# VectorE's state loop on all 750 columns, one state after the other, in place of two halves in turn

## The chip, the cores and the metric

The kernel runs on one core of a Trainium2 chip. The metric is the device time of one execution, in microseconds (us); the median of three runs is compared. PE is TensorE (PEld its weight loads), DVE is VectorE, ACT is ScalarE, POOL is GpSimd, and SP is the engine that issues most of the DMAs.

## The reference

One layer of an audio tower for a batch of 8 sequences. Two input frames are joined into one token (375 tokens of 256 channels), normalised and projected. Then comes a state-space mixer, added to its input:

```python
proj = x @ W_in.T
u, delta, BC = jnp.split(proj, 3, axis=-1)
u = conv(u) + conv_b;  delta = softplus(delta)
def step(h, xt):                      # over the tokens, for 32 states n
    h = h * jnp.exp(d_t[:, :, None] * A_T[None]) + b_t[:, None, :] * u_t[:, :, None]
    y = jnp.einsum('bdn,bn->bd', h, c_t)
out = (y + u * D_param) @ W_out.T
```

Last comes a feed-forward part with 8 experts, each 256 to 1024 to 256, whose outputs are weighted by a gate and summed. All is float32.

## The kernel before

The 256 channels lie on 128 partitions as two halves `h` (`DH = 2`), the 375 tokens along the free axis, so one state `n` of one sequence (`batch` in the code, `b` = 0 to 7) is 2 x 375 = 750 columns. The recurrence over the tokens is one instruction, a scan along the free axis. Its first decay of each half is kept at zero, so each half starts from nothing.

For each state, ACT writes the decay factors (`decays`, L730, one exponential per half, three buffers `DR`); SP loads a row of b and a row of c from DRAM to all partitions (`brow`, `crow`, two buffers each, in `row`); DVE multiplies the b row by `u` (`drive`, L1021), scans (`scan`, L1027) and multiplies the result by the c row (`weigh`, L1037) into `hs` (four buffers); POOL adds `hs` to `y` (L1170). `u` and the driven state live in PSUM (tile V). There is one driven state only: a drive overwrites what the weighing before it has read.

Every engine has a program of its own, written out in the order in which it is to run, and semaphores tie them. PE runs the experts of sequence f in 64 steps (`first`, L546, and `second`, L560) and, at given steps, small jobs ("chores") for sequence f+1 and f+2: turning the normalised input (`turn_x`, L382, at steps 13, 24 and 35), the projections, and, at step 59, the output projection of the mixer. ACT writes the decays of state n at step `n*56//32 - 1`, and POOL adds state n at step `n*56//32 + 2`, each in the same program as its work for the experts (ACT L753 and L755, POOL L1182). So ACT and POOL go at PE's pace, and DVE runs down its 32 states as its inputs come.

Between the instructions of its states DVE does other work of a sequence: for the one ahead `stats`, `moments`, `variance` and `normalise` (on x at states 2, 6, 9, 12, 16, 19, on h at states 14 to 25), for the one behind `residual_rows`, `rows_low`, `gate_sum` and `gate_rows` (states 0 to 5), and `y_begin` (state 0).

Sequence 0 runs its states while the weights are split into high and low parts, before any expert can start; I call that the setup (up to about 250 us). The last sequence has none ahead of it.

Of the kernel before, what the change touches and what calls it, by code (L numbers as in the profile page):

```python
# [8 lines left out]
ALU = mybir.AluOpType  # L9
# [103 lines left out]
def build(nc, x, tok_w, tok_b, chan, win, wout, bg, w1, w2, b2, out):  # L113
    with ExitStack() as ctx:
# [185 lines left out]
        def _(sp):  # L300
# [17 lines left out]
            def row(b, par, g, n):  # L318

                if n >= 2 or not (isinstance(b, int) and b == 0):  # L320
                    sp.wait_ge(S["weighed" if g else "driven"], 2 * (NS * b + n - 1))
                dst = (crow if g else brow)[:, n % 2, :]
                sp.dma_start(dst, bcd[par, g * NS + n].partition_broadcast(128)).then_inc(
                    row_in[g][n % 2], 16)
# [307 lines left out]
        def _(act):  # L632
# [85 lines left out]
            def decays(b, s):  # L718

                for n in range(NS):  # L720
                    if s == max(at_state(n) - 1, 0):
                        if n == 0:
                            if isinstance(b, int) and b == 0:
                                act.wait_ge(S["a_ready_neg"], 1)
                                act.wait_ge(S["a_cleared"], 1)
                            act.wait_ge(S["delta_ready"], b + 1)
                        for h in range(DH):
                            if n >= DR or not (isinstance(b, int) and b == 0):
                                act.wait_ge(S["scan_done"], 2 * (NS * b + n - DR) + h + 1)
                            fn(decay[:, n % DR, h, 1:T], dl[:, h, 1:T], ACT.Exp,  # L730
                               scale=a_s[:, h, n:n + 1]).then_inc(S["decay_ready"], 1)

            def mixer(b, s, more, par):
                behind(b, s, par)
# [143 lines left out]
        def _(dve):  # L878
# [64 lines left out]
            def boundary(b):  # L943

                dve.wait_ge(S["sp_ready"], b + 1)
                if not (isinstance(b, int) and b == 0):
                    dve.wait_ge(S["decay_ready"], 2 * NS * b)
                v.scalar_tensor_tensor(out=dl[:, :, :], in0=dx[:, :, :], scalar=0.0, in1=sp_s[:, :, :],  # L948
                                       op0=ALU.max, op1=ALU.add).then_inc(S["delta_ready"], 1)
                dve.wait_ge(S["u_padded"], DH * (b + 1))  # L950
                if isinstance(b, int) and b == 0:
                    dve.wait_ge(S["pad_zeroed"], 1)
                for k in range(KC):
                    for h in range(DH):
                        if k == 0:
                            tap = v.tensor_scalar(u[:, h, :], up0[h][:, 0:T], cw_s[:, h, 0:1], cb_s[:, h:h + 1],
                                                  ALU.mult, ALU.add)
                        else:
                            dve.wait_ge(S["tap_done"], KC * DH * b + DH * (k - 1) + h + 1)
                            tap = v.scalar_tensor_tensor(out=u[:, h, :], in0=up0[h][:, k:k + T],  # L960
                                                         scalar=cw_s[:, h, k:k + 1], in1=u[:, h, :],
                                                         op0=ALU.mult, op1=ALU.add)
                        tap.then_inc(S["tap_done"], 1)
# [46 lines left out]
                v.tensor_tensor(gsc[:, :, :], gw[:, :, :], dsc[0:P, :].unsqueeze(1).broadcast_to([P, NT, E]),  # L1010
                                ALU.mult).then_inc(S["gsc_ready"], 1)

            def drive(b, n, h):

                if h == 0:
                    dve.wait_ge(row_in[0][n % 2], 16 * (NS // 2 * b + n // 2 + 1))
                if n == 0:
                    dve.wait_ge(S["tap_done"], KC * DH * b + DH * (KC - 1) + h + 1)
                if n > 0 or not (isinstance(b, int) and b == 0):
                    dve.wait_ge(S["weighed"], 2 * (NS * b + n - 1) + h + 1)  # L1020
                v.tensor_tensor(drv[:, h, :], brow[:, n % 2, :], u[:, h, :], ALU.mult).then_inc(S["driven"], 1)  # L1021

            def scan(b, n, h):

                dve.wait_ge(S["driven"], 2 * (NS * b + n) + h + 1)
                dve.wait_ge(S["decay_ready"], 2 * (NS * b + n) + h + 1)
                v.tensor_tensor_scan(drv[:, h, :], decay[:, n % DR, h, :], drv[:, h, :], 0.0, ALU.mult,  # L1027
                                     ALU.add).then_inc(S["scan_done"], 1)

            def weigh(b, n, h):  # L1030

                if h == 0:
                    dve.wait_ge(row_in[1][n % 2], 16 * (NS // 2 * b + n // 2 + 1))
                    if n >= SL or not (isinstance(b, int) and b == 0):
                        dve.wait_ge(S["y_added"], NS * b + n - SL + 1)
                dve.wait_ge(S["scan_done"], 2 * (NS * b + n) + h + 1)
                v.tensor_tensor(hs[:, n % SL, h, :], crow[:, n % 2, :], drv[:, h, :], ALU.mult).then_inc(S["weighed"], 1)  # L1037

            def y_begin(b):

# [13 lines left out]
            def batch(b, par, more, after):  # L1054

                if after:
                    residual(b - 1)
                drive(b, 0, 0)
                for n in range(NS):
                    if n > 0:  # L1060
                        weigh(b, n - 1, 1)
                    for j in range(NT):
                        if more and n == X_STATS[j] + 1:
                            variance(b + 1, j, 0)
                        if more and n == H_STATS[j] + 1:
                            variance(b + 1, j, 1)
                    scan(b, n, 0)
                    drive(b, n, 1)
                    for j in range(NT):
                        if more and n == X_ROWS[j]:  # L1070
                            normalise(b + 1, j, 0)
                        if more and n == H_ROWS[j]:
                            normalise(b + 1, j, 1)
                    weigh(b, n, 0)
                    if n == 0:
                        y_begin(b)
                    if after and n == GATE_SUM:
                        gate_sum(b - 1)
                    for j in range(NT):
                        if more and n == X_STATS[j]:  # L1080
                            stats(b + 1, j, 0)
                        if more and n == H_STATS[j]:
                            stats(b + 1, j, 1)
                    scan(b, n, 1)
                    for j in range(NT):
                        if more and n == X_STATS[j]:
                            moments(b + 1, j, 0)
# [5 lines left out]
                        rows_low(b - 1, 1 - par)  # L1093
                    if after and n == GATE_ROWS:
                        gate_rows(b - 1)
                    if n < NS - 1:
                        drive(b, n + 1, 0)
                    for t in BY_VECTOR:
                        if isinstance(b, int) and b == 0 and n == (at_tensor(t) + TO_HIGH) * NS // STATE_STEPS + 1:
                            weight_low(t)  # L1100
                weigh(b, NS - 1, 1)
                if more:
                    boundary(b + 1)

# [34 lines left out]
        def _(pool):  # L1139
# [17 lines left out]
            def mixer(b, s, more):  # L1157
# [4 lines left out]
                        ahead_power(b + 1, j, 1)  # L1162
                for n in range(NS):
                    if s == at_state(n) + 2:
                        pool.wait_ge(S["weighed"], 2 * (NS * b + n + 1))
                        if n == 0:
                            pool.wait_ge(S["y_start"], b + 1)
                        else:
                            pool.wait_ge(S["y_added"], NS * b + n)
                        g.tensor_tensor(y[:, :, :], y[:, :, :], hs[:, n % SL, :, :], ALU.add).then_inc(S["y_added"], 1)  # L1170
# [154 lines left out]
```

## Time and profile before

| | |
|---|---|
| runs | 1446.97, 1445.77, 1442.06 us; median 1445.77 us |
| profiled execution | 1446.67 us, span 1444.9 us |
| mean granted clock of TensorE | 0.926 |
| busy in the span | PE 85%, DVE 76%, ACT 77%, POOL 77% |
| DVE instructions | 1958, of them 512 drives, 512 scans, 512 weighings |

The span is what the trace covers; the profiled execution is 1.8 us longer than its span and 0.9 us longer than the median. Times in the trace count from the start of the span. A duration is that of one instruction from its start to its end; where two instructions of one engine overlap, the start of the second lies before the end of the first. In brackets behind an instruction stands how long its engine was idle before it, and who released it.

### The profile page before, as it was taken

The numbers are of one execution on the slowest core, as the hardware profiler recorded it, in microseconds if no ns is written. First come the engines' busy times: TensorE is split into PE (matmuls) and PEld (weight loads), VectorE is DVE, ScalarE is ACT, GpSimd is POOL, SyncE is SP. The second block draws the span as 40 slices with busy tenths as digits, with TensorE's granted clock in tenths as the row PEclk, the third lists the DMA queues.
The fourth block names the chain that finished last, engine by engine and source line by source line (L and its number), as shares of the span: only waits on it lengthen the run. The fifth ranks groups of instructions, "written<-read, shape, count | busy, mean of one in ns | idle before, by whom it ended". The sixth has DMA issues, their size and how long they took to land. (4 is left out here: it accounts for less than half of the span.)

```text
span 1444.9 us, 27670 instructions
## 1 busy us (share of the span) xinstructions
PE 1233.9 (85%) x8580; PEld 894.0 (62%) x8580; DVE 1092.1 (76%) x1958; ACT 1109.0 (77%) x2048; POOL 1112.9 (77%) x1098
## 2 busy tenths in 40 slices
PE   5203253999999999999999999999999999999997
PEld 3102122777766777767677776777767776777775
DVE  2789868998699969996999789986999698930000
ACT  2777753888778878887888888787888788976665
POOL 0577764888789878997799878987898798965654
PEclk9555555999999999999999999999999999999999
DMA  7274522434144414342344224441434144400000
GB/s 243 66 233 146 180 56 59 106 100 101 38 113 98 111 34 108 105 107 51 82 123 102 77 58 112 106 100 38 116 99 102 35 110 101 110 4 12 2 1 11
DMA packets 92815, 128.42 MB, mean 89 GB/s; under 512 B 9211, under 2 KB 87356, under 8 KB 92660
## 3 DMA queue, kind: packets, MB, share of 16 engines
q1 hardware_dynamic: 86100, 116.09, 31.4%
q10 hardware_dynamic: 6560, 10.49, 2.2%
q8 instruction: 70, 1.15, 0.3%
q14 instruction: 85, 0.70, 0.2%
HBM read 122.70 MB, written 3.84 MB: 88 GB/s over the span
## 5 line engine op out<-in xcount | busy, mean ns | idle before, releaser
L1182 POOL TENSOR_TENSOR fa<-fa 128x375 f16<-128x375 f32 x512 | 448.4, 884 | 171.4 <-ACT fa L755 171.1
L560 PE MATMUL O<-w_hi,fa 128*128 128x256 f16 x3072 | 576.1, 273 | 1.6 <-POOL fa L1182 1.6
L1027 DVE TENSOR_TENSOR_SCAN V<-decay,V 128x375 f32<-128x375 f32 x512 | 476.8, 931 | 74.4 <-ACT decay L730 74.4
L1170 POOL TENSOR_TENSOR y<-y,hs 128x750 f32<-128x750 f32 x256 | 426.5, 1666 | 79.1 <-DVE hs L1037 73.0
L753 ACT ACTIVATE fa<-Z,hb_s,zs 128x375 f32<-128x375 f32 x512 | 342.5, 669 | 139.2 <-PE Z L546 127.8
L560 PE MATMUL O<-w_lo,fa 128*128 128x256 f16 x1536 | 418.9, 273 | 0.0
L755 ACT ACTIVATE fa<-Z,hb_s,zs 128x375 f16<-128x375 f32 x512 | 343.2, 670 | 2.7 <-PE O L560 2.7
L560 PEld LDWEIGHTS O<-w_hi,fa 128*128 128x128 f16 x3072 | 300.9, 98 | 62.9 <-POOL fa L1182 4.1
L730 ACT ACTIVATE decay<-dl,chan_s 128x374 f32<-128x374 f32 x512 | 281.9, 609 | 0.9 <-DVE dl L948 0.7
L1037 DVE TENSOR_TENSOR hs<-crow,V 128x375 f32<-128x375 f32 x512 | 273.3, 534 | 0.3
L1021 DVE TENSOR_TENSOR V<-brow,V 128x375 f32<-128x375 f32 x512 | 269.1, 526 | 5.0 <-DMA brow<-bc_kept 4.7
L546 PE MATMUL Z<-x2a,w_hi 128*128 128x375 f16 x1024 | 251.4, 328 | 16.1 <-ACT fa L755 14.1
L546 PE MATMUL Z<-fa,w_hi 128*128 128x375 f16 x1024 | 246.6, 323 | 4.3 <-ACT fa L755 2.4
L560 PEld LDWEIGHTS O<-w_lo,fa 128*128 128x128 f16 x1536 | 149.7, 97 | 39.8 <-issue 0.2
L546 PE MATMUL Z<-x2a,w_lo 128*128 128x375 f16 x512 | 167.8, 328 | 0.0
L546 PE MATMUL Z<-fa,w_lo 128*128 128x375 f16 x512 | 165.3, 323 | 0.0
L546 PEld LDWEIGHTS Z<-x2a,w_hi 128*128 128x128 f16 x1024 | 100.4, 100 | 69.8 <-ACT fa L755 18.0
L1193 POOL TENSOR_TENSOR fa<-fa 125x256 f32<-125x256 f32 x192 | 139.5, 755 | 2.3 <-ACT fa L764 2.3
L546 PEld LDWEIGHTS Z<-fa,w_hi 128*128 128x128 f16 x1024 | 99.4, 98 | 54.9 <-issue 7.9
L764 ACT ACTIVATE fa<-O,gcur 125x256 f32<-125x256 f32 x192 | 77.1, 485 | 2.7 <-PE O L560 2.7
L529 PE MATMUL O<-ssq,fa 128*128 128x1 f32 x32 | 8.9, 347 | 81.5 <-ACT w_hi L783 81.5
L546 PEld LDWEIGHTS Z<-x2a,w_lo 128*128 128x128 f16 x512 | 50.3, 98 | 33.4 <-issue 2.3
(161 smaller groups left out, 992.5 us busy)
## 6 DMA issues: line engine op xcount, KB each, us to landing
brow<-bc_kept SPq DMA_DIRECT2D x256, 187.5 KB, 3.1
crow<-bc_kept SPq DMA_DIRECT2D x256, 187.5 KB, 3.0
x_tok<-in_x SPq DMA_DIRECT2D x22, 250.0 KB
fa<-in_w ACTq DMA_DIRECT2D x4, 1024.0 KB, 5.9
w_hi<-in_w ACTq DMA_DIRECT2D x3, 1024.0 KB, 6.3
w_lo<-in_w ACTq DMA_DIRECT2D x3, 1024.0 KB, 7.9
out<-fa SPq DMA_DIRECT2D x8, 375.0 KB
w_hi<-in_w SPq DMA_DIRECT2D x2, 1024.0 KB, 10.1
```

The source lines that it names most:

```text
L546: last = mm(Z[:, s % ZR, 0:T], w1p[wp][:, e, k, j * 128:(j + 1) * 128], x2[par][xp][:, k, :], start=(n == 1), stop=(n == 3 * DH))
L560: last = mm(O[:, b, cols], hp[hq][:, s % HR, t * P:t * P + 128], w2p[wp][:, e, j, :], start=(j == 0 and n == 0 and t != 1), stop=(j == HJ ...
L730: fn(decay[:, n % DR, h, 1:T], dl[:, h, 1:T], ACT.Exp, scale=a_s[:, h, n:n + 1]).then_inc(S["decay_ready"], 1)
L753: fn(h32[:, s % HR, :], Z[:, s % ZR, 0:T], ACT.Relu, **args)
L755: fn(hp[0][:, s % HR, 0:T], Z[:, s % ZR, 0:T], ACT.Relu, **args).then_inc(S["relu_done"], 1)
L764: fn(tmp[:, t, :], O[0:P, b, cols], ACT.Copy, scale=gcur[:, t, e:e + 1]).then_inc(S["evac_done"], 1)
L1021: v.tensor_tensor(drv[:, h, :], brow[:, n % 2, :], u[:, h, :], ALU.mult).then_inc(S["driven"], 1)
L1027: v.tensor_tensor_scan(drv[:, h, :], decay[:, n % DR, h, :], drv[:, h, :], 0.0, ALU.mult, ALU.add).then_inc(S["scan_done"], 1)
L1037: v.tensor_tensor(hs[:, n % SL, h, :], crow[:, n % 2, :], drv[:, h, :], ALU.mult).then_inc(S["weighed"], 1)
L1170: g.tensor_tensor(y[:, :, :], y[:, :, :], hs[:, n % SL, :, :], ALU.add).then_inc(S["y_added"], 1)
L1182: g.tensor_tensor(hp[1][:, s % HR, 0:T], h32[:, s % HR, :], hp[0][:, s % HR, 0:T], ALU.subtract).then_inc(S["lo_done"], 1)
L1193: g.tensor_tensor(acc[:, t, :], acc[:, t, :], tmp[:, t, :], ALU.add).then_inc(S["acc_done"], 1)
```

## The change

Drive, scan and weigh take both halves in one instruction of 750 columns. The rows of b and c are read twice by a broadcast. Before, DVE alternated the halves: scan half 0, drive half 1, weigh half 0, scan half 1, drive half 0 of the next state, weigh half 1. After, it is drive, scan, weigh of one state, and then the next; each waits for the one just before it. The semaphores `driven`, `scan_done`, `weighed` and `decay_ready` count states in place of halves. ACT still computes the decays in two instructions, but waits for the whole scan three states back and signals only behind the second.

The other work of DVE is placed anew: `variance`, `stats` and `gate_sum` between drive and scan; `y_begin`, `normalise`, `moments`, `residual_rows`, `rows_low`, `gate_rows` and `weight_low` between scan and weigh.

```diff
 def row(b, par, g, n):                                  # SP
-    sp.wait_ge(S["weighed" if g else "driven"], 2 * (NS * b + n - 1))
+    sp.wait_ge(S["weighed" if g else "driven"], NS * b + n - 1)
...
 def decays(b, s):                                       # ACT
+    if n >= DR or not (isinstance(b, int) and b == 0):
+        act.wait_ge(S["scan_done"], NS * b + n - DR + 1)
     for h in range(DH):
-        if n >= DR or not (isinstance(b, int) and b == 0):
-            act.wait_ge(S["scan_done"], 2 * (NS * b + n - DR) + h + 1)
-        fn(decay[:, n % DR, h, 1:T], dl[:, h, 1:T], ACT.Exp,
-           scale=a_s[:, h, n:n + 1]).then_inc(S["decay_ready"], 1)
+        last = fn(decay[:, n % DR, h, 1:T], dl[:, h, 1:T], ACT.Exp, scale=a_s[:, h, n:n + 1])
+    last.then_inc(S["decay_ready"], 1)
...
+def drive(b, n):                                        # DVE
+    dve.wait_ge(row_in[0][n % 2], 16 * (NS // 2 * b + n // 2 + 1))
+    if n == 0:
+        dve.wait_ge(S["tap_done"], KC * DH * (b + 1))
+    if n > 0 or not (isinstance(b, int) and b == 0):
+        dve.wait_ge(S["weighed"], NS * b + n)
+    v.tensor_tensor(drv, brow[:, n % 2, :].unsqueeze(1).broadcast_to([128, DH, T]), u,
+                    ALU.mult).then_inc(S["driven"], 1)
+def scan(b, n):
+    dve.wait_ge(S["driven"], NS * b + n + 1)
+    dve.wait_ge(S["decay_ready"], NS * b + n + 1)
+    states = flat[:, DH * T:2 * DH * T]
+    v.tensor_tensor_scan(states, decay[:, n % DR, :, :].rearrange("p h t -> p (h t)"), states, 0.0,
+                         ALU.mult, ALU.add).then_inc(S["scan_done"], 1)
+def weigh(b, n):
+    dve.wait_ge(row_in[1][n % 2], 16 * (NS // 2 * b + n // 2 + 1))
+    if n >= SL or not (isinstance(b, int) and b == 0):
+        dve.wait_ge(S["y_added"], NS * b + n - SL + 1)
+    dve.wait_ge(S["scan_done"], NS * b + n + 1)
+    v.tensor_tensor(hs[:, n % SL, :, :], crow[:, n % 2, :].unsqueeze(1).broadcast_to([128, DH, T]), drv,
+                    ALU.mult).then_inc(S["weighed"], 1)
...
 for n in range(NS):                                     # DVE, batch
+    drive(b, n)
     ... variance(b + 1, j, 0 or 1) at X_STATS[j] + 1, H_STATS[j] + 1
+    ... stats(b + 1, j, 0 or 1) at X_STATS[j], H_STATS[j]
+    if after and n == GATE_SUM: gate_sum(b - 1)
+    scan(b, n)
+    if n == 0: y_begin(b)
     ... normalise(b + 1, j, 0 or 1) at X_ROWS[j], H_ROWS[j]
     ... moments, residual_rows, rows_low, gate_rows, weight_low
+    weigh(b, n)
...
                     if s == at_state(n) + 2:            # POOL
-                        pool.wait_ge(S["weighed"], 2 * (NS * b + n + 1))
+                        pool.wait_ge(S["weighed"], NS * b + n + 1)
```

## Rows read from the trace of the kernel before

**Rows 1.** Busy tenths of PE and DVE in 40 slices of the span.

```profile
PE   5203253999999999999999999999999999999997
DVE  2789868998699969996999789986999698930000
```

**Rows 2.** Waits of PE and DVE, 252 to 1260 us: total, times, longest.

```profile
PE C L382 <- DVE x_tok L919: 17.0, 10, 1.9
PE Z L546 <- ACT fa L755: 7.7, 6, 3.5
...
DVE V L1021 <- DMA brow<-bc_kept: 3.9, 6, 1.8
```

**Rows 3.** Groups of DVE by form: busy us, mean ns of one, idle before.

```profile
L1027 DVE TENSOR_TENSOR_SCAN V<-decay,V 128x375 f32<-128x375 f32 x512 | 476.8, 931 | 74.4 <-ACT decay L730 74.4
L1037 DVE TENSOR_TENSOR hs<-crow,V 128x375 f32<-128x375 f32 x512 | 273.3, 534 | 0.3
L1021 DVE TENSOR_TENSOR V<-brow,V 128x375 f32<-128x375 f32 x512 | 269.1, 526 | 5.0 <-DMA brow<-bc_kept 4.7 <-issue 0.2
```

**Rows 4.** Timeline of DVE, one state: start, duration, instruction.

```profile
434.02 0.93 DVE L1027 TENSOR_TENSOR_SCAN V<-decay,V 128x375 f32<-128x375 f32 x1
434.87 0.52 DVE L1021 TENSOR_TENSOR V<-brow,V 128x375 f32<-128x375 f32 x1
435.30 0.53 DVE L1037 TENSOR_TENSOR hs<-crow,V 128x375 f32<-128x375 f32 x1
...
437.49 0.93 DVE L1027 TENSOR_TENSOR_SCAN V<-decay,V 128x375 f32<-128x375 f32 x1
```

**Rows 5.** Timeline of DVE: instructions that wait for the one just ahead.

```profile
358.01 0.93 DVE L1027 TENSOR_TENSOR_SCAN V<-decay,V 128x375 f32<-128x375 f32 x1
358.98 0.55 DVE L1037 TENSOR_TENSOR hs<-crow,V 128x375 f32<-128x375 f32 x1
...
373.70 0.31 DVE L975 BATCH_NORM_AGGREGATE mv<-st 125x2 f32<-125x6 f32 x3 [0.16 <-DVE st L971]
```

**Rows 6.** Timeline of ACT, DVE and PE: sequence 2 up to its first turning.

```profile
379.16 2.09 ACT L730 ACTIVATE decay<-dl,chan_s 128x374 f32<-128x374 f32 x4
379.86 0.94 DVE L1027 TENSOR_TENSOR_SCAN V<-decay,V 128x375 f32<-128x375 f32 x1 [4.84 <-ACT decay L730]
...
408.38 0.68 DVE L919 TENSOR_SCALAR x_tok<-x_tok,mvn,rsn 125x512 f32<-125x512 f32 x1
409.11 0.65 PE L382 MATMUL C<-ident,x_tok 125*128 125x125 f32 x4 [1.44 <-DVE x_tok L919]
```

**Rows 7.** Timeline of all engines: sequence 2, states 9 to 12.

```profile
420.87 0.69 DVE L901 BATCH_NORM_STATS2 stn<-x_tok 125x6 f32<-125x512 f32 x1 [0.96 <-DMA x_tok<-in_x]
427.58 1.78 POOL L1170 TENSOR_TENSOR y<-y,hs 128x750 f32<-128x750 f32 x1 [1.02 <-DVE hs L1037]
432.08 0.84 ACT L740 ACTIVATE h<-h0n 125x768 f32<-125x768 f32 x1 [3.69 <-POOL fa L1177]
435.08 0.49 PE L546 MATMUL Z<-fa,w_hi 128*128 128x375 f16 x2 [1.11 <-ACT fa L755]
```

**Rows 8.** Timeline of the last sequence (7): state 10, and states 16 to 29.

```profile
1192.96 0.55 DVE L1021 TENSOR_TENSOR V<-brow,V 128x375 f32<-128x375 f32 x1 [1.75 <-DMA brow<-bc_kept]
1201.53 0.81 PE L546 MATMUL Z<-x2a,w_hi 128*128 128x375 f16 x2 [3.49 <-ACT fa L755]
1214.08 0.94 DVE L1027 TENSOR_TENSOR_SCAN V<-decay,V 128x375 f32<-128x375 f32 x1 [1.42 <-ACT decay L730]
1262.17 0.55 DVE L1037 TENSOR_TENSOR hs<-crow,V 128x375 f32<-128x375 f32 x1
1265.06 1.56 POOL L1170 TENSOR_TENSOR y<-y,hs 128x750 f32<-128x750 f32 x1
```

**Rows 9.** Timeline of POOL and ACT at the end of the setup.

```profile
240.74 1.51 POOL L1170 TENSOR_TENSOR y<-y,hs 128x750 f32<-128x750 f32 x1 [1.86 <-DVE hs L1037]
247.61 0.66 ACT L753 ACTIVATE fa<-Z,hb_s,zs 128x375 f32<-128x375 f32 x1 [11.10 <-POOL fa L1269]
```

More of the change, by code:

```diff
@@ L946, in boundary @@
                 if not (isinstance(b, int) and b == 0):
-                    dve.wait_ge(S["decay_ready"], 2 * NS * b)
+                    dve.wait_ge(S["decay_ready"], NS * b)
                 v.scalar_tensor_tensor(out=dl[:, :, :], in0=dx[:, :, :], scalar=0.0, in1=sp_s[:, :, :],
@@ L1011, in gate_rows @@
                                 ALU.mult).then_inc(S["gsc_ready"], 1)
-            def drive(b, n, h):
-                if h == 0:
-                    dve.wait_ge(row_in[0][n % 2], 16 * (NS // 2 * b + n // 2 + 1))
+            def drive(b, n):
+                dve.wait_ge(row_in[0][n % 2], 16 * (NS // 2 * b + n // 2 + 1))
                 if n == 0:
-                    dve.wait_ge(S["tap_done"], KC * DH * b + DH * (KC - 1) + h + 1)
+                    dve.wait_ge(S["tap_done"], KC * DH * (b + 1))
@@ L1019, in drive @@
                 if n > 0 or not (isinstance(b, int) and b == 0):
[L1020 to L1037, printed above, removed]
+                    dve.wait_ge(S["weighed"], NS * b + n)
@@ L1057, in batch @@
                     residual(b - 1)
-                drive(b, 0, 0)
                 for n in range(NS):
-                    if n > 0:
-                        weigh(b, n - 1, 1)
+                    drive(b, n)
                     for j in range(NT):
@@ L1066, in batch @@
                             variance(b + 1, j, 1)
-                    scan(b, n, 0)
-                    drive(b, n, 1)
+                    for j in range(NT):
+                        if more and n == X_STATS[j]:
+                            stats(b + 1, j, 0)
+                        if more and n == H_STATS[j]:
+                            stats(b + 1, j, 1)
+                    if after and n == GATE_SUM:
+                        gate_sum(b - 1)
+                    scan(b, n)
+                    if n == 0:
+                        y_begin(b)
                     for j in range(NT):
@@ L1073, in batch @@
                             normalise(b + 1, j, 1)
[L1074 to L1084, printed above, removed]
                     for j in range(NT):
@@ L1095, in batch @@
                         gate_rows(b - 1)
-                    if n < NS - 1:
-                        drive(b, n + 1, 0)
                     for t in BY_VECTOR:
@@ L1100, in batch @@
                             weight_low(t)
-                weigh(b, NS - 1, 1)
+                    weigh(b, n)
                 if more:
```

## The prediction, as it was put down before the result

> **What bounds the kernel now.** I read the busy slices first. From about slice 8 on PE is busy nine tenths and more to the end; before it, in the setup, PE mostly waits and DVE is the fullest engine [rows 1]. DVE is idle for the whole of the last phase. So DVE can set the time in two ways only: in the setup, and where PE, in the later stretch, is held up by something that DVE makes.
>
> The waits of PE show how much that is. From 252 to 1260 us PE waited 17.0 us for `x_tok` (DVE's `normalise`), and 7.7 us on its expert matmuls behind ACT [rows 2]. Read in time, a sequence goes like this. ACT writes the first decays at PE's step 64, which is step 0 of the sequence. DVE has waited 4.84 us for them and then runs without a gap, as it is behind; at state 6 it normalises x, and PE has waited 1.44 us for it [rows 6]. At state 10 POOL waits 1.02 us for the weighing; right behind that addition POOL makes the start of `acc`, ACT has waited 3.69 us for it, and PE has waited 1.11 us for ACT [rows 7]. So the stretch from the first decay to the weighing of state 10 is one chain on DVE that comes out in PE. From state 17 on DVE waits for POOL and for decays, both at PE's pace, and has time to spare until the sequence ends. The question is how much longer the change makes the first eleven states.
>
> **One state before and after.** A whole state took 437.49 - 434.02 = 3.47 us. Start to start a scan takes 0.85, a drive 0.43 and a weighing 0.46 [rows 4], while the durations are 0.931, 0.526 and 0.534 [rows 3]: an instruction that waits for nothing starts about 0.09 before the end of the one ahead. One that waits for the one ahead does not. At the end of a sequence there is no other half left, and the weighing starts 0.04 behind the end of its scan, 358.98 against 358.94 [rows 5]. After the change all three of a state stand like that.
>
> No row has 750 columns of these forms, so I bound them: a second half costs at most what a whole instruction costs, 0.526 in a drive, and at least nothing. The nearest row is the start-to-start time, 0.43, which holds the columns and some fixed cost. I put that fixed cost at a tenth of it (an estimate; between none and all of the 0.09 of overlap), so 0.39 more for a drive or a weighing and 0.78 for a scan: 0.92, 1.71 and 0.93. With three gaps of 0.035 a state is 3.56 + 0.10 = 3.66: 0.19 longer than 3.47. Three instructions fewer save three fixed costs, and the overlap that is lost costs more.
>
> The gap is the number on which this hangs. Its bounds are -0.09, as between instructions that wait for nothing [rows 4], which makes a state 3.29, and 0.16, the longest that DVE shows behind its own instruction [rows 5], which makes it 4.04. I take 0.035, since the row has the same scan, the same weighing and the same wait.
>
> Other work of DVE that now stands between two of the three fills the gap and the lost overlap: each such place gives back 0.12.
>
> [...]
>
> **State 6, the first turning of x.** The scan now waits for both decays. The four take 2.09, so the second ends 0.50 behind the first [rows 6], and the scan of state 0 starts 0.50 later; its drive is wholly done by then. Old work from that scan to `normalise` of state 6: 6 x 3.47 + 0.85 + 0.43 = 22.1. New: 2.71 for the rest of state 0, 5 x 3.66, and drive and scan of state 6, 2.58 = 23.6. With the 0.50 that is 2.0 more, less five filled places (states 0, 2 twice, 3, 5) at 0.12: **1.4 later**. PE's wait of 1.44 becomes 2.8.
>
> **State 10, the addition.** The weighing of state 7 comes 2.68 + 7 x 3.66 - (8 x 3.47 + 0.09) + 0.50 - 0.72 = 0.2 later. SP issues the load of the next x behind that weighing, and DVE's `stats` at state 9 waits for it (0.96 [rows 7]); so `stats` is 0.2 later too. It now stands ahead of the whole scan, where before half of state 9 was done. What is left of the state is 1.63 + 0.07 + 0.93 in place of 0.85 + 0.07 + 0.43 + 0.53, 0.75 more. State 10 adds 3.66 in place of 3.53. So the weighing of state 10 is **1.05 later**. But before, the drive of state 11 stood ahead of the second half of that weighing, and waited for its row of b: 3.9 us in all, 1.75 of it in the last sequence, which leaves about 0.43 for each of sequences 2 to 6 [rows 2, 8]. After, the weighing comes first, and the row has 2 us more. So net about 0.6 later.
>
> **What PE loses.** PE comes to the second place 1.4 late, less the wait that it had there: 7.7 - 3.49 over five sequences, 0.84 [rows 2, 8]; so 0.56. It goes on when the later of the two is there: sequence by sequence about 0.65. Five sequences: **+3.3 us**. From state 12 on the extra is covered: PE turns the second x well after it is ready, and DVE, by then no longer behind, waits for POOL at state 17 and for decays at the end (the 74.4 us of its scans [rows 3] lie mostly there and at the starts of sequences). If that cover were gone, each sequence would pay up to 32 x 0.19.
>
> **The last sequence** has no `stats`. There the row of b came 1.75 late in front of the weighing of state 10, and PE waited 3.49 for what follows [rows 8]. After, that weighing is free of it: 10 x 3.66 + 2.68 - (11 x 3.47 + 0.09 + 1.75) + 0.50 - 0.48 = **-0.7**. From state 16 on DVE ran without a gap to the end; 0.4 ahead at state 16, it loses 0.19 a state, so it is 2.1 late at state 29. POOL added that state 2.35 behind its weighing [rows 8], so this is just covered.
>
> **The setup.** DVE is waited for by POOL, POOL by ACT, ACT by DVE. Where a scan waits for a decay, the new order is ahead after it: scan and weighing end 3.2 behind the first decay in place of 3.47 + 0.09. It loses 0.19 a state until the next such wait, 3 to 6 states on, and has filled places on the way. I put batch 0 at -0.3. In sequence 1 POOL's `hidden_scales` and the first relu (11.10 us of waiting) hang on the weighing of state 3 [rows 9]: +0.37 for a whole first drive, 2.68 + 3 x 3.66 - (4 x 3.47 + 0.09) - 0.48, together **-0.4**.
>
> SP's waits by whole states change nothing: a row is asked for right behind the drive or weighing two states back, as before, and now has some 6 us until it is used. No wait of ACT for a scan shows before, so the coarser wait has room. POOL's semaphore moves with the weighing, priced above.
>
> **Sum.** -0.3 - 0.4 + 3.3 - 0.7 = +1.9 on the profiled 1446.67 (span 1444.9), 1448.6; that run was 0.9 above the median, so **1447.7** against the median. About 0.3% (4.3 us) is what a measurement of this kernel can tell from no change; this is inside.
>
> **The rivals.**
> *The turning of x is not absorbed* (slower). If PE does not get its 0.84 back at the second place, since POOL and ACT there move with PE, each of the five sequences pays the whole 1.4: 7.0 in place of 3.3, 1451.4. It decides for slower from 1.1 a sequence on. For it: POOL and ACT run at PE's pace. Against it: POOL waits for DVE there, not for PE [rows 7].
> *A wider gap* (slower). At 0.16 a state costs 0.57 more. State 10 is then 4.4 late in five sequences, +22; the last sequence loses its cover, some +5; the setup +2.6: about 1476. Against it: that row has another instruction and a signal in between.
> *A held instruction starts like one that waits for nothing* (faster): a state is 3.29, 0.37 less than I take. State 10 is ahead of PE, the second wait is gone, and of the first 0.4 is left: -1.9 in five sequences, -3.5 in the last, -3.5 in the setup: about 1430. For it: fewer instructions and the same columns. Against it: the 0.04 [rows 5].
> [...]
> *The waits at the places newly chosen vanish* (faster): `stats` finds its load landed, and the earlier order in the setup carries through; -2 to -5 in all, 1441 to 1444, of which the lower part counts as faster.
>
> **Chances.** Forecast, within 0.3%: 0.56, with its own range 1442 to 1450. Turning not absorbed: 0.16. Wider gap: 0.10. Gap as between free ones: 0.10. Waits vanish: 0.08, half of it within 0.3%. Faster 0.14, within 0.60, slower 0.26. The range leaves out the two ends of the gap: 1439 to 1457.
>
> **What would show it.** 768 instructions of DVE in place of 1536, with 0.92, 1.71 and 0.93, and starts 0.03 to 0.04 behind the end of the one ahead: each of these failing breaks the first term. PE's wait at the first turning near 2.8 and its next wait for ACT near 0.3; `stats` at state 9 waiting 1.5; no wait for a row of b ahead of state 10's weighing; POOL still not waiting for DVE from state 16 of the last sequence on. The forecast is wrong if `gate_sum`, now half a state earlier, has to wait for ACT, or if 750 columns of PSUM cost more than twice 375 do.

## The result: 1.5% slower

The changed kernel took 1468.16 us (median of 4 runs, 1462.58 to 1469.95) against 1446.01 us (4 runs, 1442.06 to 1446.97) for the kernel before on the same chip: a ratio of 1.0152, 95% interval 1.0118 to 1.0186. The prediction was 1447.7 with a range of 1439 to 1457. It was wrong, and on the slow side.

The profiled spans are 1444.9 and 1468.1. Five marks in the timelines say where the 23.2 us between them lie:

| from, to | before | after | difference |
|---|---|---|---|
| start, first scan | 50.41 | 50.54 | +0.1 |
| first scan, first expert matmul of sequence 1 | 198.48 | 197.44 | -1.0 |
| that matmul, third turning of x in sequence 1 | 61.03 | 64.07 | +3.0 |
| five sequences, to the third turning in sequence 6 | 767.90 | 784.84 | +16.9 |
| that turning, the end | 367.08 | 371.21 | +4.1 |

So the setup gained, as forecast, and the sequences lost far more than the 3.3 us that they were given. The groups of DVE by form come first (busy us, mean ns of one, idle before); they answer to [rows 3].

```profile
L1028 DVE TENSOR_TENSOR_SCAN V<-decay,V 128x750 f32<-128x750 f32 x256 | 440.8, 1722 | 58.5 <-ACT decay L730 53.4
L1020 DVE TENSOR_TENSOR V<-brow,V 128x750 f32<-128x750 f32 x256 | 241.7, 944 | 26.1
L1037 DVE TENSOR_TENSOR hs<-crow,V 128x750 f32<-128x750 f32 x256 | 239.0, 934 | 26.4 <-DVE V L1028 3.3
```

The durations are what was forecast: 1.722, 0.944 and 0.934 against 1.71, 0.92 and 0.93. New is the idle time in front of every drive and every weighing: 26 us over 256 of each, 0.10 a time. The timeline of DVE over one state, which answers to [rows 4], shows where it lies (start, duration, instruction):

```profile
432.96 1.72 DVE L1028 TENSOR_TENSOR_SCAN V<-decay,V 128x750 f32<-128x750 f32 x1
434.81 0.94 DVE L1037 TENSOR_TENSOR hs<-crow,V 128x750 f32<-128x750 f32 x1
435.86 0.94 DVE L1020 TENSOR_TENSOR V<-brow,V 128x750 f32<-128x750 f32 x1
436.84 1.73 DVE L1028 TENSOR_TENSOR_SCAN V<-decay,V 128x750 f32<-128x750 f32 x1
```

From the end of the scan (434.68) to the weighing there are 0.13 us, from the weighing's end (435.75) to the drive 0.11, from the drive's end (436.80) to the next scan 0.04. A state is 3.88 us, 0.41 more than the 3.47 of before, where 0.19 had been forecast.

The waits of PE from 252 to 1280 us (total, times, longest) answer to [rows 2]:

```profile
PE C L382 <- DVE x_tok L919: 23.5, 10, 3.0
PE C L401 <- DVE sp_s L919: 5.5, 5, 1.5
PE Z L546 <- ACT fa L755: 5.0, 3, 3.6
```

The wait for `x_tok` has grown by 6.5, a wait for `sp_s` (the turning of the tokens) is new, and the one for ACT has shrunk. In sequence 2, against [rows 6] and [rows 7] (timelines of DVE, PE and ACT):

```profile
384.09 1.72 DVE L1028 TENSOR_TENSOR_SCAN V<-decay,V 128x750 f32<-128x750 f32 x1 [4.95 <-ACT decay L730]
413.18 0.81 DVE L919 TENSOR_SCALAR x_tok<-x_tok,mvn,rsn 125x512 f32<-125x512 f32 x1
414.05 0.86 PE L382 MATMUL C<-ident,x_tok 125*128 125x125 f32 x4 [2.64 <-DVE x_tok L919]
424.61 0.69 DVE L901 BATCH_NORM_STATS2 stn<-x_tok 125x6 f32<-125x512 f32 x1 [0.97 <-DMA x_tok<-in_x]
436.47 0.84 ACT L740 ACTIVATE h<-h0n 125x768 f32<-125x768 f32 x1 [1.48 <-POOL fa L1171]
```

PE waits 2.64 where it waited 1.44, and its wait for ACT behind state 10 is gone. In the five sequences the waits that PE's timeline lists add up to 34.4 us against 27.0. That is 7.4 of the 16.9; the other 9.6 are work that PE did more slowly. These are the stretches of two microseconds behind that turning (length, busy us and instructions of PE, PEld, DVE, ACT, POOL, then the granted clock of TensorE, DMA share, GB/s):

```profile
412.00:414.00 2.00, 0.00 (x0) 0.00 (x0) 2.00 (x3) 0.10 (x1) 1.71 (x3) 1.00 0.74 157
414.00:416.00 2.00, 1.95 (x9) 1.25 (x10) 1.86 (x3) 1.06 (x3) 1.08 (x1) 0.59 0.07 22
416.00:418.00 2.00, 2.00 (x11) 1.35 (x10) 1.87 (x2) 1.70 (x4) 2.00 (x3) 0.56 0.66 140
418.00:420.00 2.00, 2.00 (x18) 1.48 (x17) 1.86 (x3) 1.38 (x4) 2.00 (x4) 1.00 0.24 62
```

Behind the wait the granted clock is 0.59 and 0.56 in these two stretches and 1.00 in the next, and PE gets through 9 and 11 instructions in a stretch where that next one has 18. What one such fall costs can be read from sequence 4 of the same trace, where the first turning happened not to wait. From the turning to the same later matmul:

```profile
414.05 0.86 PE L382 MATMUL C<-ident,x_tok 125*128 125x125 f32 x4 [2.64 <-DVE x_tok L919]
418.14 0.48 PE L373 MATMUL C<-ident,ssr 125*8 125x125 f32 x3
...
728.51 0.59 PE L382 MATMUL C<-ident,x_tok 125*128 125x125 f32 x4
730.88 0.48 PE L373 MATMUL C<-ident,ssr 125*8 125x125 f32 x3
```

4.09 against 2.37: 1.72 us. In stretches of ten microseconds the clock is below 1.00 between 300 and 1460 us at 310, 410, 570, 710, 940, 1040, 1090 and 1220 (710 and 1090 run on into the next stretch), in each of them behind a wait of 1.9 to 3.6 us (at 710 one of 2.55 that the profile puts down to no engine). Not every such wait is followed by a fall: behind the 3.01 that ended at 883 the clock stayed at 1.00. In the kernel before there is one such place between 260 and 1260, behind the 3.49 of [rows 8]. Six of the places lie in the five sequences, 310 among them: 6 x 1.72 = 10.3 (an estimate, from one fall), near the 9.6.

The last sequence, against [rows 8] (timelines of PE and POOL):

```profile
1222.21 0.49 PE L546 MATMUL Z<-x2a,w_hi 128*128 128x375 f16 x2 [3.59 <-ACT fa L755]
1276.03 0.28 PE L560 MATMUL O<-w_hi,fa 128*128 128x256 f16 x1 [1.61 <-POOL fa L1176]
1288.38 1.51 POOL L1164 TENSOR_TENSOR y<-y,hs 128x750 f32<-128x750 f32 x1 [1.23 <-DVE hs L1037]
```

POOL now waits for DVE near the end, which before it never did from state 16 on.

### The profile page after: what moved, and what is told of

The parts are those of the page before. It is cut to its first block, busy times and chain, and to the rows that moved or that the text cites. A ratio compares the mean times of both kernels' runs of the same rounds, so it can differ in the third digit from the quotient of the medians.

```text
span 1468.1 us, 26311 instructions
## 1 busy us (share of the span) xinstructions
PE 1245.1 (85%) x8580; PEld 898.4 (61%) x8580; DVE 1098.2 (75%) x1190; ACT 1111.2 (76%) x2048; POOL 1112.4 (76%) x1098
## 4 chain that ended last, share of the span: by engine, by line
PE 36%; DVE 22%; issue 18%; POOL 16%; ACT 4%; DMA 2%; DVEq 0%; POOLq 0%; SPq 0%; ACTq 0%
PE Z L546 14%; PE O L560 14%; DVE V L1028 9%; POOL y L1164 7%; DVE hs L1037 7%; DVE V L1020 4%; POOL fa L1176 4%; POOL fa L1187 3%; PE C L408 2%; PE C L462 2%; DMA x_tok<-in_x 2%; POOL w_lo L1213 1%; ACT decay L730 1%; ACT w_hi L795 1%; PE C L415 1%
## 5 line engine op out<-in xcount | busy, mean ns | idle before, releaser
L1028 DVE TENSOR_TENSOR_SCAN V<-decay,V 128x750 f32<-128x750 f32 x256 | 440.8, 1722 | 58.5 <-ACT decay L730 53.4
L1020 DVE TENSOR_TENSOR V<-brow,V 128x750 f32<-128x750 f32 x256 | 241.7, 944 | 26.1
L1037 DVE TENSOR_TENSOR hs<-crow,V 128x750 f32<-128x750 f32 x256 | 239.0, 934 | 26.4 <-DVE V L1028 3.3
L546 PE MATMUL Z<-fa,w_hi 128*128 128x375 f16 x1024 | 249.7, 326 | 2.5 <-issue 2.5
L560 PEld LDWEIGHTS O<-w_lo,fa 128*128 128x128 f16 x1536 | 150.3, 98 | 40.3 <-issue 0.6
L546 PEld LDWEIGHTS Z<-fa,w_hi 128*128 128x128 f16 x1024 | 100.6, 99 | 53.7 <-issue 10.3
```

Source lines behind the costliest of these rows:

```text
L546: last = mm(Z[:, s % ZR, 0:T], w1p[wp][:, e, k, j * 128:(j + 1) * 128], x2[par][xp][:, k, :], start=(n == 1), stop=(n == 3 * DH))
L560: last = mm(O[:, b, cols], hp[hq][:, s % HR, t * P:t * P + 128], w2p[wp][:, e, j, :], start=(j == 0 and n == 0 and t != 1), stop=(j == HJ ...
L1020: v.tensor_tensor(drv, brow[:, n % 2, :].unsqueeze(1).broadcast_to([128, DH, T]), u, ALU.mult).then_inc(S["driven"], 1)
L1028: v.tensor_tensor_scan(states, decay[:, n % DR, :, :].rearrange("p h t -> p (h t)"), states, 0.0, ALU.mult, ALU.add).then_inc(S["scan_done ...
L1037: v.tensor_tensor(hs[:, n % SL, :, :], crow[:, n % 2, :].unsqueeze(1).broadcast_to([128, DH, T]), drv, ALU.mult).then_inc(S["weighed"], 1)
```

## The experiments

Two things had to be told apart: why the gaps are 0.13, 0.11 and 0.04, and whether a longer state explains the loss. All ratios are to the kernel before in the same set of runs.

**The order of the waits.** The weighing waits for its row of c, for POOL's earlier addition and for its scan; the drive for its row of b and for the weighing. The trace records which semaphores each instruction waits for. In the changed kernel 250 of the 256 drives carry the wait for their row of b, 238 of the 256 weighings the one for their row of c, and all 256 scans the one for `driven`, each the wait that was written first; their other waits stand on separate instructions ahead. The other 18 weighings carry the wait for POOL, and the other six drives, each of a state 0, carry `tap_done` or `weighed`. So no weighing carries the wait for its scan, and none of the 248 drives that come behind a weighing carries the wait for it: those start 0.10 behind it. The theory: a carried wait costs 0.04, one on an instruction of its own 0.10 to 0.13. The rival: the gap belongs to the pair of operations.

```
 def drive(b, n):                                # e1_wait_order
+    if n > 0 or not (isinstance(b, int) and b == 0):
+        dve.wait_ge(S["weighed"], NS * b + n)
     dve.wait_ge(row_in[0][n % 2], ...)
-    if n > 0 or not ...: dve.wait_ge(S["weighed"], NS * b + n)
 def weigh(b, n):
+    dve.wait_ge(S["scan_done"], NS * b + n + 1)
     dve.wait_ge(row_in[1][n % 2], ...)
...
 def scan(b, n):                                 # e7_scan_swap, alone
+    dve.wait_ge(S["decay_ready"], NS * b + n + 1)
     dve.wait_ge(S["driven"], NS * b + n + 1)
-    dve.wait_ge(S["decay_ready"], NS * b + n + 1)
```

> The changed kernel with the waits of drive and weigh written in another order: the wait for VectorE's own instruction ahead (weighed, scan_done) first, the waits for the rows and for POOL behind it. In the changed program the compute instruction carries only the wait that is written first, and the others stand on a separate wait instruction ahead of it; so in weigh and drive the wait that ends last is on the separate one, in scan it is on the scan itself. Theory (the separate wait instruction makes the gap): scan to weigh 0.13 and weigh to drive 0.10 us both fall to 0.04, as drive to scan has; a state takes 3.72 in place of 3.88 us and the time falls by 7 to 14 us, to about 1457. Rival (the gap belongs to the form, an operand read by a broadcast): the gaps stay at 0.13 and 0.10, a state 3.88, the time within 0.3% of 1468.

> The changed kernel with the two waits of the scan exchanged: the one for the decays first, the one for the drive, which ends last, second. Theory, that a wait which is not the first one written costs 0.06 to 0.09 us more: the gap between drive and scan goes from 0.04 to 0.10 to 0.13, a state from 3.88 to 3.94 to 3.97 us, and the time, at the 64 us per us of a state that lie between the changed kernel and its version with the waits in the other order, by 4 to 6 us: ratio 1.018 to 1.020. Rival, that the gap belongs to the pair of operations (scan into weighing, weighing into drive) and not to the order of the waits: the gap stays 0.04 and the time at 1.015.

The dependent wait first: 1455.51, ratio 1.0077 (1.0049 to 1.0104). The scan's waits exchanged: 1468.66, 1.017 (1.0143 to 1.0198). The timeline of DVE over one state, first of the one, then of the other:

```profile
416.02 0.94 DVE L1037 TENSOR_TENSOR hs<-crow,V 128x750 f32<-128x750 f32 x1
417.09 0.94 DVE L1020 TENSOR_TENSOR V<-brow,V 128x750 f32<-128x750 f32 x1
418.07 1.73 DVE L1028 TENSOR_TENSOR_SCAN V<-decay,V 128x750 f32<-128x750 f32 x1
419.83 0.94 DVE L1037 TENSOR_TENSOR hs<-crow,V 128x750 f32<-128x750 f32 x1
420.80 0.94 DVE L1020 TENSOR_TENSOR V<-brow,V 128x750 f32<-128x750 f32 x1
```

```profile
436.96 0.94 DVE L1020 TENSOR_TENSOR V<-brow,V 128x750 f32<-128x750 f32 x1
438.01 1.73 DVE L1028 TENSOR_TENSOR_SCAN V<-decay,V 128x750 f32<-128x750 f32 x1
439.87 0.94 DVE L1037 TENSOR_TENSOR hs<-crow,V 128x750 f32<-128x750 f32 x1
440.91 0.94 DVE L1020 TENSOR_TENSOR V<-brow,V 128x750 f32<-128x750 f32 x1
```

With the dependent wait first the gaps ahead of the scan, of the weighing and of the last drive shown are 0.03 to 0.04, and the state is 3.71; with the scan's waits exchanged all 256 scans carry the wait for the decays, the gap ahead of the scan is 0.11 and the state 3.95. One gap stayed wide: the first drive shown starts 0.13 behind its weighing (416.96). So it is ahead of the drive of every even state from 2 on in sequences 1 to 6, where a state takes 3.80. In the trace of this version, the one with the dependent wait first, 238 weighings carry the wait for their scan. In these 90 drives it records the wait for the weighing on a register instruction ahead, against the order written, and the row on the drive itself; in 157 others the drive carries the wait for the weighing and starts 0.03 to 0.04 behind it. So the gap follows the wait that an instruction carries, in both directions, and the rival falls. The order of the waits alone is worth about half of the loss. In the five sequences this version is 8.3 us shorter than the changed kernel. PE's waits for `x_tok` are the same there (21.4 and 21.0 us); what is gone are 4.0 us of waits for `sp_s` and three of the six falls of the clock. The time of the second run is not told apart from the changed kernel's: the expected 4 to 6 us are as wide as the intervals, and in the five sequences it stands where the changed kernel does (156.7 us each against 157.0).

**The turning of x two steps later**, in the changed kernel: `AT_X` begins with 15 in place of 13.

> The changed kernel with TensorE's first turning of the next x at step 15 in place of 13; VectorE's program is as it was. TensorE then reaches the turning some 4 us later and should not wait for x_tok there (2.6 to 3.0 us before), nor lose its clock behind that wait. Theory (the chain through the addition of state 10 takes over): the wait turns up on the expert matmul behind ACT, 3 us and more long, the clock falls there instead, and the time is within 0.5% of 1468. Rival (the first turning is what costs): 1.3 us of longer wait and about 1.7 us of work at the lower clock go in each of five or six sequences, 1450 to 1454.

1465.6, 1.0157 (1.0134 to 1.018), where the changed kernel had 1.0152: nothing gained. The wait for `x_tok` fell from 23.5 to 12.7 us, while those for ACT and POOL rose, from 5.0 to 9.6 and from 2.4 to 8.0. With states this long DVE is late at every place where PE meets it; moving one place hands the wait on. The falls of the clock in the five sequences went from six to two as well, and yet these sequences are only 2.2 us shorter (782.62). So the price of a fall cannot simply be taken off for each one that goes; where the rest went these runs do not show.

**Nothing merged.** The change's order with halves: both driven, both scanned, both weighed, the other work at the change's places. The first version keeps the change's coarse waits for the decays, the second has each half wait for its own.

```
 for n in range(NS):
     drive(b, n, 0)
+    drive(b, n, 1)
...
     scan(b, n, 0)
+    scan(b, n, 1)
...
     weigh(b, n, 0)
+    weigh(b, n, 1)
```

> Everything of the change but the merging: drive, scan and weigh on halves again (375 columns, six instructions a state), both halves of each before the next, the other work where the changed kernel has it, and the decays waited for and signalled as a whole. Each instruction has one between it and the one that it needs. Theory (the length of a state makes the loss): a state takes 3.47 us, no gaps, and the time is back at 1446 to 1450. Rival (the new places of the other work, or the waits for both decays, make the loss): the time stays at 1460 or more.

> The order of the change with halves and nothing merged: both halves driven, then both scanned, then both weighed, the other work at the change's places, each half waiting for its own decays and ScalarE for each half's scan, as before. The version with the coarse waits for decays took 0.9962 of the kernel before. Theory, that its gain comes from the places of the other work and not from the waits: 0.995 to 0.998 again. Rival, that fewer waits on ScalarE and VectorE made it: at 1.000, within 0.002.

Coarse waits: 1438.05, 0.9962 (0.995 to 0.9975). A wait for each half: 1436.25, 0.9938 (0.992 to 0.9957). Both beat the kernel before, so neither the places nor the coarser waits cost what the change lost: the merging did. A state of these versions takes 3.47 to 3.48 us, as before. The gain of the second over the kernel before lies mostly at the end of the profiled span: 362.1 us from the third turning of sequence 6 in place of 367.1. In the last sequence the weighing of state 10 no longer stands behind a drive that waits for its row (PE's timeline, against [rows 8]):

```profile
1195.78 0.49 PE L546 MATMUL Z<-x2a,w_hi 128*128 128x375 f16 x2 [1.95 <-ACT fa L755]
```

1.95 in place of 3.49, and the granted clock of the ten microseconds from 1190 is 1.00, where before the stretch from 1200 had 0.66.

**The length of a state by itself.** An instruction whose result nobody reads lengthens each state without merging anything: statistics of 336 columns in the kernel before, then of 336 and of 160 columns in the version with halves in the change's order.

```
     scan(b, n, 0)
+    v.bn_stats(fill[:, :], u[:, 0, 0:336])      # or 0:160
```

> The kernel before with one more instruction of VectorE in each state, a statistic over 336 columns of u whose result nobody reads, some 0.41 us start to start: the length by which the change makes a state longer, with nothing else of it. Theory (a longer state is all there is to it): a state takes 3.88 us, TensorE's waits for x_tok grow to 2.5 us and more, its clock falls behind them, and the time rises by 15 to 30 us, to 1461 to 1476. Rival (the loss comes with the order or the coarse waits): under 1455.

> The version with the change's order and places but halves (a state of 3.48 us, 0.9938 of the kernel before), with one more VectorE instruction in each state, between the two scans: statistics of 336 columns whose result nobody reads, some 0.40 us, so that a state takes 3.88 us as in the changed kernel. Theory, that the length of a state is the whole loss of the merging: ratio 1.012 to 1.018, as the changed kernel's 1.015. First rival, that the merging costs something beside the length (one late signal in place of two early ones): below 1.010. Second rival, that the added instruction itself disturbs more than its length, as the 1.030 of the kernel before with the same instruction suggests: above 1.022.

> The same with statistics of 160 columns, some 0.24 us, so that a state takes 3.72 us as in the merged version with the dependent waits first (1.0077). Theory, that the length of a state is the whole loss: ratio 1.005 to 1.010, with first turnings that wait 2.5 us and more in some sequences and some stretches of a lowered clock. Rival, that the loss follows the number of merged signals and not the length: below 1.000.

The states were as long as meant (3.87, 3.89 and 3.71), but the times were 1486.26 (1.030, 1.0274 to 1.0326), 1495.35 (1.0347, 1.0327 to 1.0368) and 1479.58 (1.0229, 1.0207 to 1.0252): all above what the theory expected; of the rivals the second one of the 336 columns in the change's order, above 1.022, came true. A filled state is not as good as a merged one of the same length. The rows of a state that also normalises x show one reason. DVE's timeline, in the merged version with the dependent wait first, and then with halves and 160 columns of filling:

```profile
434.27 0.94 DVE L1020 TENSOR_TENSOR V<-brow,V 128x750 f32<-128x750 f32 x1
436.88 1.07 DVE L919 TENSOR_SCALAR x_tok<-x_tok,mvn,rsn 125x512 f32<-125x512 f32 x1
438.83 0.94 DVE L1020 TENSOR_TENSOR V<-brow,V 128x750 f32<-128x750 f32 x1
```

```profile
437.41 1.00 DVE L1022 TENSOR_TENSOR V<-brow,V 128x375 f32<-128x375 f32 x2
440.22 1.07 DVE L920 TENSOR_SCALAR x_tok<-x_tok,mvn,rsn 125x512 f32<-125x512 f32 x1
442.11 0.54 DVE L1022 TENSOR_TENSOR V<-brow,V 128x375 f32<-128x375 f32 x1
```

Less the 1.07 of the normalising, the first state takes 4.56 - 1.07 = 3.49, 0.22 less than a free one of 3.71: the other work fills the gap. The second takes 4.70 - 1.07 = 3.63, only 0.08 less. From the addition that opens a sequence to its first `normalise` it is 38.8 us in the changed kernel and in its version with the other wait order, 40.3 and 41.1 with the two fillings in the change's order, 37.6 before (means of five sequences). The filled kernel before has 39.8. What a later `normalise` sets off is seen in PE: the first turning, where it waits longest, waits 3.7 to 3.8, 4.5 to 4.7 and 4.1 to 4.4 us in the three filled versions (four of the five sequences), against 2.6 to 3.0 in the merged ones. In the five sequences the three are 30.9, 38.2 and 31.0 us longer than the kernel before. Of that 10.1, 21.0 and 12.8 are longer waits; the other 20.8, 17.2 and 18.2 are work done more slowly, at a mean granted clock of 0.97, 0.98 and 0.97, against 0.99 in the merged version with the other wait order and 1.00 before. So the filling is no clean measure of length: its excess lies in longer waits of PE and, by about half to two thirds, in work at the lower clock behind them. The runs that bear on the length are the merged ones and their counterpart in halves: 3.48 us a state gives 0.996 with the same coarse waits, 3.71 and 3.80 in turn give 1.0077, 3.88 gives 1.0152.

**The clock.** Ten transposes of the identity ahead of the first and third turning's wait keep PE at work where it stood idle, in the changed kernel and in its version with the other wait order. They write into the bank that the turning then overwrites.

```
 def turn_x(b, j, s=0):
+    x_rows, _, bank = place(b, j, s)
+    if s and j != 1:
+        for k in range(10):
+            nc.tensor.transpose(bank[0:P, 0:P], ident[0:P, 0:P], ident[0:P, 0:P])
     pe.wait_ge(S["xhat0_ready"], NT * b + j + 1)
```

> The changed kernel with ten more transposes of the identity on TensorE, written into the bank of the turning and overwritten by it, ahead of the first and of the third turning's wait for x_tok in every sequence (some 1.6 us of work where the engine stood idle 1.8 to 3.0 us). It computes nothing that is used. Theory, that part of the loss is the granted clock which falls to about half after these waits: the ten-microsecond stretches of 0.83 at 310, 410, 570, 940, 1040 and 1090 go back to 1.00, worth some 1.7 us each; other waits take about half of it back, so 5 to 10 us less than the changed kernel (ratio to the kernel before 1.008 to 1.012, against 1.015). Rival, that the clock's fall costs nothing that another engine would not take: the clock goes up and the time stays within 2 us of the changed kernel, or rises by what the transposes add.

> The changed kernel with the dependent wait written first in the drive and in the weighing (a state of 3.71 us) and with the same ten idle-time transposes ahead of the first and third turning. The version with the wait order alone has waits of 2.6 to 3.0 us at the first turning and four stretches at a lowered clock, three of them behind such a wait. Theory: without these some 5 us less than the wait order alone, ratio 1.002 to 1.006, near 1448 us, which is the time that the prediction gave. Rival, that the rest of the loss is VectorE's length alone: ratio stays at 1.0077.

1463.69, 1.0123 (1.0098 to 1.0149), and 1451.4, 1.0032 (1.0014 to 1.0049), against 1.0152 and 1.0077 without them. Useless work made both shorter. With the other wait order, the stretches of ten microseconds around the first turnings of sequences 2 and 3, without and with the transposes (columns as above):

```profile
410.00:420.00 10.00, 7.54 (x46) 5.32 (x47) 9.70 (x9) 6.06 (x13) 8.80 (x10) 0.83 0.44 100
570.00:580.00 10.00, 10.00 (x65) 6.95 (x63) 8.45 (x8) 7.72 (x16) 9.50 (x10) 0.86 0.56 149
```

```profile
410.00:420.00 10.00, 9.47 (x69) 6.93 (x70) 9.47 (x9) 7.97 (x17) 8.80 (x11) 1.00 0.38 101
570.00:580.00 10.00, 10.00 (x70) 6.86 (x69) 8.49 (x10) 8.50 (x17) 8.19 (x9) 1.00 0.46 140
```

The clock is back. Not at every place: with the other wait order one fall of three stayed in the five sequences (870), and in the changed kernel two of six (570 in part, 0.91, and 710, 0.83), while the stretch from 880 has 0.83 where it had 1.00. The profiled five sequences are 2.6 us shorter than without in the former and 3.7 us in the latter, less than 1.7 for each place mended; the transposes take time of their own, and what else takes the difference was not measured. In size the pair with the other wait order is the clearer one, its intervals only touch (at 1.0049); those of the other pair overlap.

**A version that beats both.** The halves in the change's order, each waiting for its own decays, with the turnings moved: first and third, or the third alone.

```
-AT_X, AT_TOK, AT_T1 = (13, 24, 35), ...
+AT_X, AT_TOK, AT_T1 = (15, 24, 36), ...         # e12_place_third: (13, 24, 36)
```

> The version with halves in the change's order (0.9938), with TensorE's first turning of x two steps later (15 in place of 13) and its third one step later (36 in place of 35), so that the waits of some 1.9 us at both go. Theory, that these waits are on the path that sets the end: six sequences get some 1 us shorter each, ratio 0.988 to 0.992. Rival, that the chain behind the turning (ScalarE's copy, the next layer's wait) only takes the wait over, as the same step did in the changed kernel, where it gave 2.5 us at most: 0.993 to 0.996.

> The same version with only the third turning one step later (36 in place of 35). Its wait of 1.84 us comes once in each of six sequences. Theory, that it is on the path: some 1 us per sequence, ratio 0.989 to 0.992. Rival, that the next step waits as much later: 0.993 to 0.996.

1431.16, 0.9906 (0.9892 to 0.992), and 1433.5, 0.9916 (0.9901 to 0.9931), where the same halves without a moved turning had 0.9938. The first has the lowest median found, 1% below the kernel before, but the two are not told apart. PE's waits from 252 to 1300 us in the first:

```profile
PE Z L546 <- ACT fa L755: 7.6, 7, 1.9
PE C L382 <- DVE x_tok L919: 5.4, 6, 1.0
```

The wait for `x_tok` is down from 19.6 to 5.4, that for ACT up from 1.9 to 7.6; from 250 to 1420 us no stretch of ten microseconds has a clock below 1.00. With the third turning alone the wait for `x_tok` is 13.5 and that for ACT still 1.9. So nearly all of the gain comes with one step for the third turning. The first turning's two steps handed the wait on to ACT and what they added, 0.001, is not told apart from nothing, as they gave nothing in the changed kernel.

## Why the prediction was wrong

**The gap.** The step that failed first is "I take 0.035, since the row has the same scan, the same weighing and the same wait". The row of [rows 5] is right, and the merged instructions behind a carried wait show just that (0.03 to 0.04). But the weighing in that row waits for its scan alone, while the merged drive and weighing wait for a row as well, written first, so that the wait that decides stands on another instruction. Their gaps are 0.11 and 0.13, a state is 3.88 and not 3.66. The rival "a wider gap" had the right direction, put at 0.16 for all three; its 1476 is above what 0.28 in all gave.

**What a long wait of PE leaves behind.** The sum counts waits and nothing behind them. With the gap near the forecast (states of 3.71 and 3.80 in turn, where 3.66 stood) the waits come out near the forecast: in the version with the other wait order the listed waits of the five sequences are 30.55 against 27.04, +3.5 where +3.3 was put down; the first turning waits 2.6 to 3.0, where 2.8 stood; the last sequence's 3.49 is 2.83, where -0.7 stood. The five sequences are nevertheless 8.6 us longer and not 3.5. The other 5.1 are slower work, as much as three falls of the clock, 3 x 1.72, and three are there. This cost was to be read in the trace before: the stretch behind the wait of 3.49 had a clock of 0.66, the one behind the 1.44 of [rows 6] had 1.00. So lengthening a wait from the one towards the other could have a price of its own, and no step asked for it. It is the larger part of what this version still loses: with the transposes in the waits 1.0077 became 1.0032. Which long waits are followed by a fall stays open (3.01 without one and 1.92 with one in the changed kernel).

**The cover.** "From state 12 on the extra is covered" holds with the other wait order: no wait for `sp_s` shows there. At 3.88 it fails, with 5.5 us of such waits, and in the last sequence the forecast that the 2.1 of lateness is "just covered" fails too, since POOL waits up to 1.23 there. Both follow mostly from the gap; with the other wait order POOL still waits once, 0.83.

**What held.** The durations of the merged instructions. The setup: the first expert matmul starts at 247.98 in place of 248.89, -0.9 where -0.3 and -0.4 stood. PE's next wait for ACT near 0.3 (mostly gone). No drive waits for a row of b, and `gate_sum` does not wait for ACT. The gap that other work fills: 0.22 given back, more than the 0.12. The first turning's wait came out near its 2.8 (2.6 to 3.0 in four of the five sequences), but that was in part luck: it is 2.64 in sequence 2 with a state of 3.88 and 2.61 with the other wait order, so it does not bear on the gap. With the shorter states `gate_rows` at state 5 begins 0.3 earlier, its first instruction takes 0.53 in place of 0.25, and the lead is gone. Put too high was the wait of `stats` at state 9: 0.97 in sequence 2 where 1.5 stood, hardly more than the 0.96 of [rows 7].

**The other rivals.** A turning that is not absorbed is not what happened: the wait for ACT did shrink. A gap as between free instructions, for a state of 3.29, is not there either: the merged instructions start 0.04 to 0.13 behind the end of the one ahead, against 0.09 before it for instructions in halves that wait for nothing just ahead. Fewer instructions did not pay for that. Of the waits that were to vanish at the new places, that of `stats` did not: it sums to 4.7 us before, 6.1 in the changed kernel and 9.5 in the halves that each wait for their own decays. The drive's wait for its row did shrink, from 3.9 to none in the changed kernel and to 1.0 in those halves. The new order gained 0.4 to 0.6% when the halves were kept; how much of it is that wait was not taken apart.

## What to carry to other kernels

Here two halves in turn hid the hand-over between dependent instructions: they started about 0.09 before the end of the one ahead, where the merged ones start 0.04 to 0.13 behind it. Before merging such halves, count each hand-over by a row in which the instruction has the same set of waits in the same order, and write the wait that ends last first (1.0152 became 1.0077). When a step makes an engine wait longer, ask what the engine's clock does behind the wait (0.59 and 0.56 behind the 2.64 us here), and price that apart from the wait. And split an edit into its order and its merging: here the new order of the work alone was a gain (0.9938) that the merging hid.

## What the runs showed of the hardware that was not expected

A dependent VectorE instruction started 0.03 to 0.04 us behind the end of the one ahead where its own wait was the deciding one (157 drives and 148 weighings of the version with the other wait order), and 0.10 to 0.13 us behind where that wait stood on a separate instruction (248 drives and 145 weighings of the changed kernel). TensorE, idle for 2.64 us, came back at a granted clock of 0.59 and 0.56 in the next two stretches of two microseconds and lost 1.72 us on the same work; a wait of 3.01 in the same trace left the clock at 1.00. In the version with the other wait order, useless transposes in such waits brought the clock back to 1.00 at two of three places in the five sequences and made the kernel 0.45% shorter (1.0077 to 1.0032).
